# Two graph layers: the next group's transposes move ahead of both projections

## What was changed

In each of the three engines' `group`, the work on the next group's transposes comes before z instead of between z and v. TensorE's wait before it overwrites a bank of z is now on ScalarE's biased copy of the group before, no longer on VectorE's remainder. Since `z_raw` was protected through that wait, ScalarE now waits itself for VectorE's remainder of the group before, ahead of overwriting `z_raw`.

```diff
@@ project_z (TensorE) and group
                     if again:
-                        pe.wait_ge(zv_ready, 4 * (g - 1) + half + 1)
+                        pe.wait_ge(z_biased, HALVES * (g - 1) + half + 1)
...
             def group(i, slot, again):
+                transpose_group(i + slot, 1 - slot, True)
                 project_z(i, slot, again)
-                transpose_group(i + slot, 1 - slot, True)
                 project_v(i, slot, again, s_bank[2:])
@@ z_hi (ScalarE) and group
                     if again:
                         act.wait_ge(z_stored[slot], 16 * GT * i)
+                    need(act, zv_ready, 4 * (g - 1) + half + 1)
...
             def group(i, slot, again):
+                group_hi(i + slot, 1 - slot)
                 z_hi(i, slot, again)
-                group_hi(i + slot, 1 - slot)
                 v_hi(i, slot, s_bank[2:])
@@ group (VectorE)
             def group(i, slot):
+                group_lo(i + slot, 1 - slot)
                 z_lo(i, slot)
-                group_lo(i + slot, 1 - slot)
                 for pair in range(2):
                     v_lo(i, slot, pair, s_bank[2:])
                 sum_c(i + slot, 1 - slot)
```

## What the kernel has to compute

```python
# x (4096, 256), adj (4096, 4096), all fp32
x = layernorm(x + relu((adj @ x) @ W.T + b))            # first layer
q, k, v = x @ Wq.T + bq, x @ Wk.T + bk, x @ Wv.T + bv   # second layer
a = q @ k.T / 16 + adj + adj
x = layernorm(x + softmax(a, axis=-1) @ v)
```

## Where the time went without the edit

| | us |
|---|---|
| median of 3 runs | 1210.61 (1205.39 to 1213.28) |
| the profiled execution | 1211.37 (span 1209.7) |
| TensorE busy in the span | 1176.3 (97%) |
| between the layers, 399 to 456 us of the span: TensorE waits for VectorE's `x1T_split` | 3.2, in 5 waits |
| 410 to 450 us: TensorE busy | 8.48, 9.15, 9.58, 9.41 of each 10 |
| the same: VectorE busy | 8.09, 9.25, 8.39, 9.24 of each 10 |

### Profiler output for the unedited kernel

How to read it: one execution, slowest core, us unless ns; L and a number is a source line. 1 busy time by engine, 2 the same in 40 slices (tenths; PEclk the granted TensorE clock), 3 DMA queues, 4 the chain that set the end, 5 groups by cost and what they waited for, 6 DMA issues and landing times.

```text
span 1209.7 us, 22226 instructions
## 1 busy us (share of the span) xinstructions
PE 1176.3 (97%) x6266; PEld 1003.1 (83%) x6266; DVE 813.1 (67%) x1384; ACT 496.4 (41%) x741; POOL 600.5 (50%) x1086
## 2 busy tenths in 40 slices
PE   7999999999999999899999999999999999999985
PEld 7888888888888887788888888888888888888874
DVE  6666566566565685767767767767767767767764
ACT  6534334333332572343343343343343343343351
POOL 0277777777777530343443443443444443444443
PEclk9999999999999999899999999999999999999997
DMA  8666766766765588789889988889789789788882
GB/s 257 219 217 213 232 208 219 232 212 217 232 213 172 150 245 227 189 206 210 210 198 218 209 199 220 205 205 214 205 209 217 198 210 211 203 213 209 203 169 48
DMA packets 153000, 249.33 MB, mean 206 GB/s; under 512 B 16560, under 2 KB 111536, under 8 KB 152976
## 3 DMA queue, kind: packets, MB, share of 16 engines
q1 hardware_dynamic: 148416, 236.58, 74.1%
q0 software_dynamic: 4560, 12.46, 3.2%
HBM read 160.89 MB, written 20.97 MB: 150 GB/s over the span
## 4 chain that ended last, share of the span: by engine, by line
PE 90%; DMA 2%; DVE 2%; issue 2%; ACT 1%; POOL 1%; SPq 1%; ACTq 0%; DVEq 0%; POOLq 0%
PE o_bank L470 20%; PE o_bank L577 18%; PE s_pair L410 11%; PE s_pair L412 11%; PE s_pair L411 11%; PE o_bank L472 10%; PE o_bank L579 9%; ACT z_raw L707 1%; DMA dealt<-scores 1%; DMA z_tile<-z_scratch 1%; SPq L364 0%; DMA adj_ring<-in_adj 0%; DMA x_raw<-in_xT 0%; DVE pT L954 0%; DVE pT_split L802 0%
## 5 line engine op out<-in xcount | busy, mean ns | idle before, releaser
L577 PE MATMUL o_bank<-rhs_split,pT_split 128*128 128x512 f32 x1024 | 365.2, 395 | 9.6 <-DVE pT_split L802 6.1
L470 PE MATMUL o_bank<-rhs_split,a_split 128*128 128x512 f32 x1024 | 362.1, 399 | 0.0
L1170 POOL TENSOR_TENSOR pT_split<-pT,pT_split 128x512 fp32r<-128x512 f32 x126 | 163.4, 1297 | 372.3 <-ACT pT_split L749 371.5
L579 PE MATMUL o_bank<-rhs_split,pT_split 128*128 128x256 f32 x1024 | 288.5, 282 | 0.0
L472 PE MATMUL o_bank<-rhs_split,a_split 128*128 128x256 f32 x1024 | 287.6, 281 | 0.0
L749 ACT ACTIVATE pT_split<-pT 128x512 fp32r<-128x512 f32 x252 | 145.5, 624 | 324.9 <-DVE pT L954 324.1
L577 PEld LDWEIGHTS o_bank<-rhs_split,pT_split 128*128 128x128 f32 x1024 | 193.4, 189 | 54.6 <-POOL pT_split L1170 8.6
L470 PEld LDWEIGHTS o_bank<-rhs_split,a_split 128*128 128x128 f32 x1024 | 192.4, 188 | 47.8
L675 ACT ACTIVATE a_split<-a_raw 128x1024 fp32r<-128x1024 f32 x128 | 135.5, 1061 | 212.7 <-DMA a_raw<-in_adjT 175.4
L802 DVE TENSOR_TENSOR pT_split<-pT,pT_split 128x512 fp32r<-128x512 f32 x126 | 128.8, 1022 | 118.8 <-ACT pT_split L749 118.8
L410 PE MATMUL s_pair<-x1T_split,z_tile 128*128 128x512 f32 x512 | 207.0, 404 | 0.2 <-DMA z_tile<-z_scratch 0.2
(11 more groups left out here) (111 smaller groups left out, 1079.5 us busy)
## 6 DMA issues: line engine op xcount, KB each, us to landing
a_raw<-in_adjT SPq DMA_DIRECT2D x128, 512.0 KB, 6.0
adj_ring<-in_adj SPq DMA_DIRECT2D x128, 512.0 KB, 5.2
dealt<-scores SPq DMA_DIRECT2D x512, 128.0 KB, 4.0
z_scratch<-z_stage SPq DMA_DIRECT2D x32, 256.0 KB, 3.3
z_tile<-z_scratch SPq DMA_DIRECT2D x32, 256.0 KB, 3.7
x_raw<-in_xT SPq DMA_DIRECT2D x8, 512.0 KB, 4.3
resid<-in_x SPq DMA_DIRECT2D x32, 128.0 KB, 2.3
x_scratch<-normed POOLq DMA_DIRECT2D x32, 128.0 KB, 2.2
```

What stands on the lines that cost most here:

```text
L470: pe.matmul(o_bank[slot][:, :], a_split[:, slot, c, HI, cols], rhs_split[:, jt, :, :], start=(jt == 0), stop=False)
L577: pe.matmul(o_bank[slot][:, :], pT_split[:, piece % 4, HI, k, :], rhs_split[:, jt, :, :], start=(jt == 0), stop=False)
L579: done = pe.matmul(o_bank[slot][:, D:2 * D], pT_split[:, piece % 4, LO, k, :], rhs_split[:, jt, HI, :], start=False, stop=(jt == TILES - 1))
L1170: pool.tensor_tensor(pT_split[:, PP * c % 4, LO], turned[:, 0:GT], pT_split[:, PP * c % 4, HI].bitcast(F32), ALU.subtract).then_inc(pT_lo_ ...
```

## Timing with the edit

New time over old: 1.0029, so close to no change.

The changed kernel takes 1215.68 us against 1212.2 us for the kernel before (medians); the ratio of the times is 1.0029, 95% interval 1.0017 to 1.0041, so about 3.5 us more. The profiled execution took 1220.0 us (span 1218.2), at the upper end of its kind. Of its 8.5 us over the profiled execution of before, 5.8 lie ahead of the first scores (459.22 against 453.38 us); the other 2.7 us lie in the second layer, whose code the change doesn't touch.

What follows compares the result with a forecast made beforehand. The prediction took the wait for each group's load, behind z's stores, to bound the steps between the layers at 7.6 us: 1210.6 + 2 = 1212.5 us, range 1206 to 1217 us.

Steps and rivals of the forecast that it cites:

- The loop through the load: Between the layers, z's remainder, its stores, the load behind them and the transposes set 7.6 us a step, against 7.15 before.
- less overlap with GpSimd: Between the layers, GpSimd's product should overlap z's remainder less; 0.5 of the 15.7 us for two steps was allowed.
- What the new order frees: Between the layers, TensorE's own work would set about 6.65 us a step, at most 3 us less in all.
- The size: Between the layers, four or five steps governed by the load add about 2 us, giving 1212.5 us.
- Behind the stretch: After the scores' start, which moves from 453.4 to about 455.4 us, nothing changes.
- a load that lands sooner: Between the layers, the load lands sooner than allowed, TensorE's work sets the step, and the time ends at 1208 us.

## Looking back

### Why the prediction was right, and where its terms were short

**The main cause.** TensorE waits for the load of the next group because that load stands behind the four stores of z in SyncE's queue, and the new order asks for it sooner. The waits are 6.0 us in the changed kernel and none in the kernel before. With the load moved ahead of the stores in the changed kernel, and nothing else, the waits are gone and the kernel takes 1207.29 us, 0.9971 of the time before (0.9958 to 0.9984), where the changed kernel takes 1.0029 (1.0017 to 1.0041). The two orders cross:

| | load behind the stores | load ahead of the stores |
|---|---|---|
| transposes between z and v (before) | 54.2 us in the stretch | 54.2 us, ratio 1.0003 (0.9987 to 1.002) |
| transposes first (the change) | 57.5 us, ratio 1.0037, and 60.2 us, ratio 1.0029 | 50.9 us, ratio 0.9971 |

The 57.5 us are of the kernel with the new order alone (z's banks released as in the kernel before), the 60.2 us of the changed kernel; the difference between these two executions is the clock, below.

**The loop through the load** was forecast from the trace of before: z's start to its remainder, the stores, a load behind them, its landing, and the transposes now ahead of z; 15.2 us for two steps, 7.6 each. The trace shows 15.2 us from the transposes at 425.49 to those at 440.68, and the terms agree one by one: z started 0.8 us after the transposes (forecast 1.0), its remainder ended 6.0 us later (6.4, less 0.5 allowed for less overlap with GpSimd), the load was issued 3.8 us behind that (3.8), and the next transposes came 4.6 us later (4.5). The load waits although it needs nothing from the stores: with the queue's order swapped, the load of group 3 was issued at 400.77 us and not at 411.27. The Trainium skill says in DMA: Bandwidth & Descriptors (Anatomy of one DMA, the path through GpSimd) that a DMA's wait is taken ahead of the DMA engines: "any semaphore wait happens on the issuing sequencer before dispatch". The trace agrees for SyncE's queue: the stores were issued from 432.55, 0.24 us after the remainder's end, and the load only at 436.08, behind them.

**What the new order frees** was forecast as at most 3 us: TensorE's own work would set about 6.65 us a step. With the load ahead of the stores a step takes 6.49 us, and the stretch is 3.3 us shorter than before (50.9 against 54.2). So the idea behind the change was worth about what was forecast, and the queue turned it into a loss.

**The size was too small.** The forecast was 2 us more; measured are 3.5 (by the interval, 2.1 to 5.0). The range of 1206 to 1217 us held the time of the kernel before as well, so that the result lies in it shows little; the direction and the loop are what the forecast got right. Its sum took all of the four or five steps that the loop governs alike at 7.6 us. But the first loop took 17.2 us (transposes at 399.04 to those at 416.26), not 15.2. In it the four stores took 4.16 us to issue where the steps read for the forecast had 2.79, which is 1.4 of the 2.0 us; the load was issued at 411.27 and TensorE idled 3.47 us. In the kernel with the new order alone, whose clock held, the stretch is 3.2 us longer than before (57.5 against 54.2) where 2 were forecast.

**The clock** is a second term, and the forecast didn't have it. The profiled execution of the changed kernel ran at half clock (0.50) for 5.6 us behind that idling, and its stretch is 2.7 us longer than that of the new order alone, whose clock held (1.00) after 3.65 us of idling. Executions seem to differ in this: the mean granted clock was 0.990 or less in 10 of 22 executions of the changed kernel and in 5 of 10 with the new order alone, but in none of 10 with the first wait filled by added work and none of 35 of the kernel before. In the changed kernel the median of those 10 is 1216.3 us and of the other 12 is 1214.4; with the new order alone the two halves differ by 0.3 us, so the clock's share stays open. The Trainium skill says in TensorE: Matmul & The Clock Gate (Part 1: The HAM clock gate) that the point at which the clock rises differs from run to run. No run here tests that; what differs here is whether it falls. With added matmul passes that fill the first wait, and no sign of a lower clock in the mean of any execution, the time was still 1.0033 of that before (1.0018 to 1.0048), so the late load, and not the clock, carries the result.

**Behind the stretch** the forecast had "nothing changes", and that may not hold. From the first scores to the end the profiled executions of the three kernels with the new order and the load behind the stores took 759.0 to 759.7 us, those of the four others, the kernel before among them, 756.1 to 756.4. With the first wait filled, the kernel took 4.0 us more than the kernel before (at least 2.2 by its interval), while the stretch of its profiled execution was only 1.9 us longer. So part of the 3.5 us probably lies there; why stays open. The swap in the queue brings this part back too (756.1).

**The rest stands apart.** Waiting for z's banks on the biased copy alone, in the old order, left the waits as they were and took 1.0014 of the time before (0.9997 to 1.0032). The forecast named a load that lands sooner as the way to a gain (1208 us). That held in part: it was its issue, not its landing, that had to come sooner.

### What to carry to other kernels

When work moves ahead in an engine's order, ask what its operands wait for, and follow that through the DMA queue in the order in which it issues: slack that hid a transfer is spent by the move. A load behind a store that waits for a late result is as late as that result. Put loads that need only a free buffer ahead of such stores, in the same change; here that alone turned 1.0029 of the time before into 0.9971.

### What the runs showed that was not expected

One of the four stores of the first group took 1.76 us to issue in the changed kernel (durations in ns: least, median, most):

```profile
L318 SPq DMA_DIRECT2D z_scratch<-z_stage x4: 543/624/1761, 406.6 to 410.2; - x4
```

All four took 4.16 us, against 2.94 us for the same group before; with the new order alone they took 4.00, with the first wait filled 3.69, and with the load ahead 4.31. What holds the issue up there is not shown.

Idling of nearly the same length was followed by a clock of 0.50 in one execution (3.47 us) and of 1.00 in another (3.65 us).

The second layer, which the change leaves alone, took 2.7 us longer in the changed kernel, all of it in its last 75 us: 685 us behind the first scores the two executions still stand level. TensorE's waits of the second layer, from the view of the whole execution, in the kernel before and then in the changed kernel:

```profile
PE o_bank L577 <- DVE pT_split L802: 6.1, 5, 3.7
PE o_bank L577 <- POOL pT_split L1170: 3.5, 1, 3.5
```

```profile
PE o_bank L577 <- DVE pT_split L803: 7.4, 5, 4.0
PE o_bank L577 <- POOL pT_split L1171: 4.3, 1, 4.3
PE s_pair L410 <- DVE row_max_of L933: 0.2, 1, 0.2
```

The wait for `row_max_of` stands in all three executions with the new order and the load behind the stores (0.2, 0.9 and 1.1 us) and in none of the other four. With one profiled execution of each kernel this is a sign and not a proof, and its cause is not shown.
